# A fused attention and feed-forward kernel: the bias that counts kept scores, and the ends of both feed-forward stages, rewritten

## The edit

In attention the bias of the count is exactly minus the least kept score (before: a value one step nearer to zero, by a maximum of two products), plus a large number where the 31st and 32nd candidates are equal. The expected count is corrected by what ACT gives as the sign of zero, which one ACT instruction finds at the start. In `feed_forward` the output norm of the last group runs on DVE alone, its rounding is interleaved tile by tile with its quantisation, its turned rows use two PSUM banks and leave in two DMAs, and all rows in `scratch_qT` begin 32 elements in instead of 1. In `bit_feed_forward` the weight casts move from ACT to DVE and POOL, ACT rounds all 8 pieces of the last block but one, the scale of the last block is spread and copied at other places in the order, and the last output rows go to PSUM banks that the first matmul has left.

```diff
-                nc.gpsimd.memset(expected[:], float(G - 2 * TOP)).then_inc(s["expected_set"], 1)
+                nc.gpsimd.memset(zeros[:], 0.0).then_inc(s["zeros_set"], 1)
+                nc.gpsimd.memset(expected[:], float(G - 2 * TOP + 1))
+                pool.drain()
+                pool.wait_ge(s["zero_signed"], 1)
+                nc.gpsimd.tensor_tensor(expected[:], expected[:], sign_of_zero[:], ALU.subtract).then_inc(s["expected_set"], 1)
...
                     for h in heads:
-                        least = tops[:, b, h, TOP - 1:TOP]
-                        nc.vector.tensor_scalar(margin[:, h:h + 1], least, -1.0 - 2.0 ** -23, 2.0 ** -80, ALU.mult, ALU.add)
+                        nc.vector.tensor_scalar(tied[:, h:h + 1], tops[:, b, h, TOP - 2:TOP - 1], tops[:, b, h, TOP - 1:TOP], 2.0 ** -100, ALU.subtract, ALU.is_lt)
                     dve.drain()
                     for h in heads:
-                        least = tops[:, b, h, TOP - 1:TOP]
-                        last = nc.vector.tensor_scalar(below[:, h:h + 1], least, -1.0 + 2.0 ** -24, margin[:, h:h + 1], ALU.mult, ALU.max)
+                        last = nc.vector.tensor_scalar(below[:, h:h + 1], tied[:, h:h + 1], BEYOND, tops[:, b, h, TOP - 1:TOP], ALU.mult, ALU.subtract)
                     last.then_inc(s["below_ready"], 1)
...
+                act.wait_ge(s["zeros_set"], 1)
+                nc.scalar.activation(sign_of_zero[:], zeros[:], ACT.Sign, bias=zeros[:, 0:1]).then_inc(s["zero_signed"], 1)
                 act.wait_ge(s["tmask_ready"], 1)
                 nc.scalar.preload_act_table_set("natural_log_exp_and_others")
...
-                    nc.gpsimd.tensor_tensor(x[:], x[:], rows["b_norm_out"][:].unsqueeze(1).broadcast_to([P, QUAD, D]), ALU.add)
+                    last = nc.gpsimd.tensor_tensor(x[:], x[:], rows["b_norm_out"][:].unsqueeze(1).broadcast_to([P, QUAD, D]), ALU.add)
+                    if g == QUADS - 1:
+                        last.then_inc(s["x_shifted"], 1)
+                        return
...
                 last_g = QUADS - 1
-                add_hidden(last_g)
-                out_moments(last_g)
-                normalise_out(last_g)
-                x_moments(last_g)
+                v = nc.vector
+                at = [xt[:, last_g % RING, k] for k in range(QUAD)]
+                dve.wait_ge(s["second_done"], FC * QUADS)
+                dve.wait_ge(s["biased"], QUADS)
+                for k in range(QUAD + 1):
+                    if k < QUAD:
+                        v.tensor_tensor(at[k], acc[:, k, :], at[k], ALU.add)
+                    dve.drain()
+                    if k:
+                        v.bn_stats(stats["out"][:, k - 1, :], at[k - 1])
+                moments("out")
+                inverse_root("out", last_g)
+                dve.wait_ge(s["x_shifted"], 1)
+                for i in range(QUAD + 3):
+                    if i < QUAD:
+                        v.tensor_scalar(at[i], at[i], mv["out"][:, i, 0:1], rstd["out"][:, i:i + 1], ALU.subtract, ALU.mult)
+                    if 1 <= i < QUAD + 1:
+                        v.tensor_tensor(at[i - 1], at[i - 1], rows["g_norm_out"][:], ALU.mult)
+                    if 2 <= i < QUAD + 2:
+                        v.tensor_tensor(x[:, i - 2], x[:, i - 2], at[i - 2], ALU.add).then_inc(s["x_ready"], 1)
+                    if 3 <= i:
+                        v.bn_stats(stats["x"][:, i - 3, :], x[:, i - 3])
+                    dve.drain()
+                moments("x")
                 normalise_x(last_g)
                 find_steps(last_g)
-                round_x(last_g)
-                quantise_x(last_g)
+                for k in range(QUAD):
+                    v.tensor_scalar(at[k], at[k], steps[:, k:k + 1], ROUND, ALU.mult, ALU.add)
+                    dve.drain()
+                    dve.wait_ge(s["q_turned"], QUAD * (last_g - 1) + k + 1)
+                    v.tensor_scalar(q[:, k], at[k], ROUND, None, ALU.subtract).then_inc(s["q_ready"], 1)
+                dve.drain()
...
-                    nc.scalar.activation(qT[:, :, k * P:(k + 1) * P], fl[1][:].bitcast(BF16)[:, 0:D].rearrange("p (c t) -> p c t", t=P),
+                    nc.scalar.activation(qT[:, :, k * P:(k + 1) * P], fl[k % 2 if g == QUADS - 1 else 1][:].bitcast(BF16)[:, 0:D].rearrange("p (c t) -> p c t", t=P),
                                          ACT.Copy).then_inc(s["qT_ready"], 1)
                     if k == 0:
                         act.wait_ge(s["rowstep_stored"], 16 * (g + 2))
                         act.dma_start(dram["rowstep"][QUAD * P * g + 1:QUAD * P * (g + 1) + 1].rearrange("(k p) -> p k", p=P), rowstep[:, g % 2],
                                       allow_slow_non_contiguous=True).then_inc(s["rowstep_stored"], 16)
-                    if k == QUAD - 1:
+                    if g == QUADS - 1 and k % 2:
+                        act.wait_ge(s["qT_ready"], QUAD * g + k + 1)
+                        half = slice((k - 1) * P, (k + 1) * P)
+                        act.dma_start(dram["qT"][:, :, MARGIN + QUAD * P * g + (k - 1) * P:MARGIN + QUAD * P * g + (k + 1) * P], qT[:, :, half]).then_inc(s["qT_stored"], 16)
+                    elif k == QUAD - 1:
                         act.wait_ge(s["qT_ready"], QUAD * (g + 1))
-                        act.dma_start(dram["qT"][:, :, QUAD * P * g + 1:QUAD * P * (g + 1) + 1], qT[:]).then_inc(s["qT_stored"], 16)
+                        act.dma_start(dram["qT"][:, :, MARGIN + QUAD * P * g:MARGIN + QUAD * P * (g + 1)], qT[:]).then_inc(s["qT_stored"], 16)
...
-                    if k:
+                    if k and g < QUADS - 1:
                         pe.wait_ge(s["qT_ready"], n)
+                    elif k:
+                        pe.wait_ge(s["qT_ready"], n - 1)
                     elif g + 2 < QUADS:
                         pe.wait_ge(s["film_read"], QUAD * (g + 3))
                     for c in range(DC):
-                        last = nc.tensor.transpose(fl[1][:].bitcast(BF16)[:, c * P:(c + 1) * P], q[:, k, c * P:(c + 1) * P],
+                        last = nc.tensor.transpose(fl[k % 2 if g == QUADS - 1 else 1][:].bitcast(BF16)[:, c * P:(c + 1) * P], q[:, k, c * P:(c + 1) * P],
...
-    BY_ACT, LAST_BY_ACT = 5, 3
+    BY_ACT = [5] * (BLOCKS - 2) + [JC, 3]
...
+        out_at = [[op[k % 2] for k in range(QUAD)] for n in range(BLOCKS)]
+        out_at[BLOCKS - 2][2:] = hp[0][:, 0, :], hp[0][:, 1, :]
+        out_at[BLOCKS - 1][:2] = hp[1][:, 0, :], hp[1][:, 1, :]
...
-                    sp.dma_start(qin[:, :, 0:w], dram["qT"][:, :, STEP * n:STEP * n + w]).then_inc(s["q_in"], 16)
+                    sp.dma_start(qin[:, :, 0:w], dram["qT"][:, :, MARGIN - 1 + STEP * n:MARGIN - 1 + STEP * n + w]).then_inc(s["q_in"], 16)
...
                 spread(1)
+                for k in range(2, HID // BANK):
+                    pool.wait_ge(s[f"w1_in{k}"], 16)
+                    nc.gpsimd.tensor_copy(W1q[:, :, k * BANK:(k + 1) * BANK], raw_w1[:, :, k * BANK:(k + 1) * BANK]).then_inc(s["w1_late"], 1)
...
-                    for j in range(BY_ACT, JC):
+                    for j in range(BY_ACT[n], JC):
                         quantise(n, j)
...
+                dve.wait_ge(s["w1_in1"], 16)
+                v.tensor_copy(W1q[:, :, BANK:2 * BANK], raw_w1[:, :, BANK:2 * BANK]).then_inc(s["w1_first"], 1)
...
                 high_x(0)
-                cast_w1(1)
                 act.wait_ge(s["taps_in"], 32)
                 for i in range(ALL + ROUND_AT):
-                    if i == 1 or i == 3:
-                        cast_w1((i + 3) // 2)
...
-                    if i % JC == SCALE_AT % JC and SCALE_AT <= i < ALL + SCALE_AT:
+                    if i % JC == SCALE_AT % JC and SCALE_AT <= i < ALL:
                         copy_scale((i - SCALE_AT) // JC)
+                    if i == ALL + ROUND_AT - JC - 1:
+                        copy_scale(BLOCKS - 1)
...
-                    if half == 0 and QUAD * n + k >= 2:
+                            pe.wait_ge(s["late_quantised"], JC - BY_ACT[n])
+                    if half == 0 and n == BLOCKS - 1 and k >= 2:
+                        pe.wait_ge(s["y_ready"], QUAD * (n - 1) + k - 1)
+                    elif half == 0 and (n == BLOCKS - 1 or n == BLOCKS - 2 and k >= 2):
+                        pe.wait_ge(s["tapped"], ALL)
+                    elif half == 0 and QUAD * n + k >= 2:
                         pe.wait_ge(s["y_ready"], QUAD * n + k - 1)
                     for f in range(JC * half, JC * (half + 1)):
-                        last = nc.tensor.matmul(op[k % 2][0:r, :], lhsT=gq[:, n % 2, f, r * k:r * (k + 1)], rhs=W2q[:, f, :], start=(f == 0), stop=(f == FC - 1))
...
+                        last = nc.tensor.matmul(out_at[n][k][0:r, :], lhsT=gq[:, n % 2, f, r * k:r * (k + 1)], rhs=W2q[:, f, :], start=(f == 0), stop=(f == FC - 1))
...
-                    if i % JC == SCALE_AT % JC and SCALE_AT <= i < ALL + SCALE_AT:
+                    if i == ALL + 2:
```

(62 more changed lines are left out.)

## The computation

```python
scores = einsum('bthd,bghd->bhtg', Q, K) / sqrt(32)         # 4 heads, 3202 keys
topv, topi = top_k(scores, 32)
probs = softmax(topv, -1)
attn = zeros_like(scores).at[..., topi].set(probs)
c_t = einsum('btg,bgd->btd', attn.mean(axis=1), ctx @ Wv)
...
h = layernorm(xt, g_ffn, b_ffn)
xt = xt + gelu(h @ W1 + b1) @ W2 + b2
x = x + layernorm(xt, g_norm_out, b_norm_out)

def act_quant(x):
    scale = 127.0 / clip(max(abs(x), axis=-1, keepdims=True), 1e-5)
    return clip(round(x * scale), -128, 127) / scale
# bit_linear quantises its input rows with act_quant, its weight to -1, 0, 1 times a mean
y = layernorm(x)
h = silu(depthwise_conv1d(bit_linear(y, w1), conv_w, conv_b))   # 3 taps, 2048 channels
x = x + bit_linear(h, w2)
```

## The kernel as it stood

| | |
|---|---|
| median of 3 runs | 4056.52 us (4056.28 to 4060.28) |
| the profiled execution | 4056.96 us, its span 4054.9 us |
| PE busy | 3206.8 us (79%) |
| DVE busy | 2984.8 us (74%) |
| ACT busy | 2264.6 us (56%) |
| POOL busy | 1599.8 us (39%) |
| mean granted TensorE clock | 0.876 of full speed |

### One profiled run, no edit

The page is one execution under the profiler, slowest core; times in us unless marked ns, Lnnn a source line. Parts: engine busy times, 40 slices in busy tenths (PEclk is TensorE's granted clock), DMA queues, the critical chain, the costliest instruction groups (busy, mean ns, idle before and its releaser), DMA issues. The chain is left out here.

```text
span 4054.9 us, 54374 instructions
## 1 busy us (share of the span) xinstructions
PE 3206.8 (79%) x17201; PEld 2132.2 (53%) x17201; DVE 2984.8 (74%) x7379; ACT 2264.6 (56%) x2920; POOL 1599.8 (39%) x1275
## 2 busy tenths in 40 slices
PE   7545858778887578777987787589999999948997
PEld 3222424444443344445755555367777777746774
DVE  7789999999999999985569997434444433458996
ACT  4575858888887798971123333133333333247784
POOL 0024635666555465565300000013333233217774
PEclk9757878888888788888998998799999999979998
DMA  8700000000000000002213333644344443330111
GB/s 315 264 21 8 10 7 10 12 10 10 12 10 9 8 10 12 10 5 91 81 45 87 91 88 85 179 124 131 120 127 130 128 130 99 99 95 31 56 49 58
DMA packets 262671, 290.52 MB, mean 72 GB/s; under 512 B 53788, under 2 KB 175790, under 8 KB 261364
## 3 DMA queue, kind: packets, MB, share of 16 engines
q1 hardware_dynamic: 241112, 254.05, 21.2%
q10 hardware_dynamic: 18236, 18.34, 1.5%
q0 software_dynamic: 3040, 14.94, 0.9%
HBM read 218.82 MB, written 68.45 MB: 71 GB/s over the span
## 5 line engine op out<-in xcount | busy, mean ns | idle before, releaser
L1094 PE MATMUL up<-ctx,attnT 128*128 128x384 f32 (+1 forms) x1664 | 706.8, 580 | 41.9 <-ACT attnT L966 41.9
L1066 PE MATMUL score<-KT,q 64*128 64x512 f32 (+1 forms) x1792 | 391.7, 531 | 381.4 <-ACT S L928 278.5
L823 DVE MAX8 cand<-S 128x8 f32<-128x146 f32 (+1 forms) x2816 | 601.2, 294 | 58.4 <-ACT S L928 39.4
L782 POOL TENSOR_TENSOR S<-S 128x512 f32<-128x512 f32 (+1 forms) x224 | 424.5, 1928 | 351.3 <-DVE S L828 351.3
L1094 PEld LDWEIGHTS up<-ctx,attnT 128*128 128x128 f32 (+1 forms) x1664 | 362.1, 228 | 311.8 <-issue 150.1
L1066 PEld LDWEIGHTS score<-KT,q 64*128 64x128 f32 x1792 | 176.9, 241 | 585.3 <-ACT S L928 431.1
L828 DVE SCALAR_TENSOR_TENSOR S<-S,tops,E 128x3202 f32<-128x3202 f32 x128 | 472.8, 3756 | 14.6 <-ACT E L957 14.6
L928 ACT ACTIVATE S<-score 128x1024 f32<-128x1024 f32 (+1 forms) x448 | 402.8, 931 | 89.9 <-PE score L1066 89.2
L2166 DVE TENSOR_TENSOR ff_gelu<-ff_whole,ff_gelu 128x512 fp32r<-128x512 f32 x128 | 97.4, 761 | 427.1 <-ACT ff_gelu L2332 427.1
L935 ACT ACTIVATE E<-S,below 128x3202 bf16<-128x3202 f32 x128 | 379.6, 2966 | 38.7 <-DVE below L865 17.9
L957 ACT ACTIVATE E<-S,ebias 128x3202 f32<-128x3202 f32 x128 | 376.2, 2963 | 22.4 <-DVE S L828 12.3
(11 more groups left out here) (407 smaller groups left out, 6011.3 us busy)
## 6 DMA issues: line engine op xcount, KB each, us to landing
s_hankel<-scratch_K SPq DMA_DIRECT2D x128, 256.0 KB, 4.4
ff_w_low<-scratch_w1l SPq DMA_DIRECT2D x112, 256.0 KB, 2.7
ff_w_low<-scratch_w2l SPq DMA_DIRECT2D x112, 256.0 KB, 2.7
xt_prep<-in_x SPq DMA_DIRECT2D x8, 1024.0 KB, 7.5
scratch_xt<-xt_prep SPq DMA_DIRECT2D x8, 1024.0 KB, 7.4
next_prep<-in_ffn_w_t POOLq DMA_DIRECT2D x8, 1024.0 KB, 11.2
q<-scratch_qt SPq DMA_DIRECT2D x128, 64.0 KB, 1.9
mod_xt<-in_x_turned SPq DMA_DIRECT2D x32, 256.0 KB, 2.7
```

The lines of the kernel that those rows point to most:

```text
L782: nc.gpsimd.tensor_tensor(S[:, b, 0, chunk(j)], S[:, b, 0, chunk(j)], S[:, b, 1, chunk(j)], ALU.add).then_inc(s["summed01"], 1)
L823: nc.vector.max(cand[:, h, 8 * k:8 * k + 8], S[:, b, h, k * SEG:min((k + 1) * SEG, G)])
L1066: last = nc.tensor.matmul(score[bank(p, j)][:, e, 0:w], lhsT=q[at, b, part, h // 2, :], rhs=KT[at, h // 2, chunk(j)], start=(part == 0), s ...
L1094: last = nc.tensor.matmul(up[:, 0:DV], lhsT=attnT[0:w, e, c - 4 * g, :], rhs=ctx[0:w, c, :], start=(c == 0), stop=(c == GC - 1))
```

## Measured

The edit saved 1.3% of the run time.

| | before | after |
|---|---|---|
| median | 4058.4 us (4 runs, 4056.28 to 4061.32) | 4007.48 us (4 runs, 4004.6 to 4008.28) |
| ratio of the runs | | 0.9873, 95% interval 0.9856 to 0.989 |
| span of the profiled execution | 4054.9 us | 4002.8 us |
| DVE busy | 2984.8 us | 2965.5 us |
| mean granted TensorE clock | 0.876 | 0.885 |

The kernel is faster by 1.27% (51.5 us, worked out from the ratio); 4036 us was forecast, and the range ended at 4025.

The account below looks back on a forecast made before the run. Four places change, each bound by a different engine, with DVE mostly counting in attention. The sum was 4056.5 - 11 - 2 - 14.5 + 5 + 2 = 4036 us, range 4025 to 4047.

Parts of the forecast that it names:

- the argument from chance: Attention: with 22 segments and 8 candidates each, some three exact searches are expected, so all three were taken as needed and kept.
- more searches through ties: Attention, strongest opposing case: new test flags call the search once or twice more, 31.5 us each, 4067 or above; slower 0.04.
- The price of a search: Attention: each exact search costs about 31.5 us, nine DVE passes of 3.5 us.
- The new threshold operations: Attention on DVE: the first small operation reads a pointer, 209 against 149 ns; 7.7 us at most, 5 lost.
- The sign of zero at the start: Before the first scores: a table load and two small operations delay them, 2 us lost.
- The end of the GELU feed-forward: Serial tail of feed_forward: norm on DVE 1.7 us, interleaved rounding and two banks 2.4, last store 7; 11 gained.
- The shorter chain: Tail of feed_forward: norm on DVE saves about 1.7 us, interleaved rounding and two banks about 2.4.
- the store: End of feed_forward: half the last store, at another alignment, lands in 3 to 4 us instead of 10.6, saving 7.
- The start of the quantised feed-forward: Start of bit_feed_forward: ACT loses a cast of 1.9 us that delays its pieces; 2 us gained.
- The end of the kernel: End of bit_feed_forward: earlier last scale, PE no longer waits for DVE, ending near 4037 instead of 4051.3; 14.5 us gained.

## Afterwards

### Why the prediction was wrong

**The main cause.** The kernel took 4007.48 us where 4036 was forecast. An exact search of attention is nine passes of DVE over the 3202 scores of one head; it runs where the count of scores kept in some row comes out above 32. The kernel before ran three of them, and the forecast took all three as needed by the data. One was not. It was raised by a single score one step of the number format below the least kept one, which the old bias, itself one step too near to zero, put exactly on the threshold. With the old instructions untouched and only the test raised from "above 0" to "above 1", that search does not run, and the kernel takes 36.1 us less (ratio 0.9911); with the new attention code alone it takes 33.6 us less, with two searches in place of three, and with the new ends of the two feed-forward stages alone 17.8 us less, with three. The new bias is exactly minus the least kept score, so such a neighbour counts as below. The failed step is the argument from chance: about three searches were to be expected from 22 segments with 8 candidates each, three were seen, and so none was held to be false and the gain from a search that goes away was put at nothing. A count that agrees with an expectation says nothing of each event in it. The forecast even had the mechanism at hand, since the diff's one numerical effect is on scores within a step of the threshold, but it priced only the other side, more searches through ties.

**The price of a search** was taken as nine passes, 31.5 us. The stretch from the first to the last count is 35.5 us shorter without it (1554.4 to 1518.9 us, between the kernel before and the same one with only its test raised). DVE's own work is as forecast, 31.5 us of it; the rest is idle time, most of it the 2.66 us ahead of DVE's next instruction, which starts 34.97 us after the search began. ACT and POOL stand nearly idle meanwhile, and PE after its first 6.4 us of work.

**The new threshold operations** were forecast to lose 5 us, with 7.7 as the bound. DVE's busy time did grow (209 instead of 149 ns each, 7.3 us between two otherwise like kernels), but the stretch only by 3.2 us. The loop had slack that took up the rest: DVE's idle time ahead of its segment maxima, waiting for ACT's copies, went from 39.2 to 34.9 us between the same two kernels. **The sign of zero at the start** was forecast to cost 2 us, with a table load. It took 0.30 us on ACT and 0.20 on POOL and needed no load of its own; the first score matmul came 0.7 us later relative to the stage (201.56 - 186.41 against 200.25 - 185.81).

**The end of the GELU feed-forward** was forecast to gain 11 us and gained 4.1. The shorter chain is as forecast: norm on DVE and interleaved rounding bring the last store 4.07 us nearer (1.7 and 2.4 forecast). The failed term is the store: half the size, beginning 64 bytes in instead of 2, it was to save 7 us, and the time from the last store to the next stage went from 11.90 to 11.84. What holds it up is the small store just before it, the row steps, 2 KB in 512 writes of 4 bytes, issued 3.2 us ahead (4.7 us ahead before the change). With that store in 128 pieces of 16 bytes, and nothing else changed, the halves land in 2.7 us instead of 10.9 and the next stage begins 3.99 us after the last one is issued. Whether half the size or the other offset would gain anything by itself is not shown: the stores of the earlier groups landed in 4.7 to 7.3 us in the kernel before and in 3.3 to 6.5 us with the new offset, but also in 4.2 to 5.5 us at the old offset in the kernel with only its test raised. These earlier stores are issued some 18 us behind their row steps; the forecast read their times as those of a free queue and did not ask why the last one took 10.6. The Trainium skill's page "DMA: Bandwidth & Descriptors", section Specifications, gives 512 B as the least transfer for full rate and says that below it the engine reads, modifies and writes. In the traces here the price of the 4-byte writes falls on others: the 528 small packets themselves take 5.1% of the 16 DMA engines' time in 5 us (3567 to 3572 us, before), and the large stores behind them wait. Pieces of 16 bytes lie below 512 B too, and behind 128 of them no wait is seen. Whether the size of the pieces or their number decides, and why the stores behind them wait, is not shown by any run here.

**The start of the quantised feed-forward** was forecast to gain 2 us, as ACT loses a weight cast: the first scaling on POOL comes 1.8 us earlier in its stage (71.5 instead of 73.3 us).

**The end of the kernel** was forecast to gain 14.5 us and gave about 14.4 (16.2 for the stage less those 1.8), in the way that was forecast. The rounding of the last block but one ends no earlier with ACT than it had with POOL, once those 1.8 us are taken off; but the last scale is copied right behind it instead of behind 16 matmuls on PE, and with output rows in free PSUM banks PE no longer waits for VectorE. Its last 128 matmuls run without a break where it had idled for 11.8 us.

With the search, the store and the small operations put right the sum lands near the measured time: 4036 us less 35.5 for the search, plus 7 for the store, and less 3 for the overpriced small operations is 4004.5, against 4007.48 measured.

### What to carry to other kernels

Where a kernel has a rare and costly branch, count its runs in the trace and ask of each one what raised it: here three tiles in 32 took such a branch, and one run less of it was worth 35.5 us, twice as much as all rescheduling. Where a false alarm raises the flag by less than a real case does, as here by 1 instead of 2, raising the bound of the test by one unit tells them apart with no other instruction changed. When the last transfer of a stage lands far more slowly than its sisters, look at what was issued a few microseconds before it rather than at its own size and alignment.

### What was not expected of the hardware

A 2 KB store to DRAM in 512 pieces of 4 bytes delays what follows. The DMA activity of the changed kernel from 3532.7 to 3548 us, in 40 slices of 0.38 us (busy tenths, then GB/s):

```profile
DMA  0024000799029099999388299476847873000000
GB/s 0 0 2 4 0 0 0 224 276 114 0 11 66 0 11 7 4 7 4 5 4 5 5 19 16 8 32 20 31 48 92 130 142 83 8 0 0 0 0 0
```

The first half of the turned rows starts at 224 to 276 GB/s and then falls, but for one slice, to 0 to 32 GB/s until about 3543.8 us, 11 us after the small store was issued, with the engines shown as busy for much of it. With 16-byte pieces the same stretch (3529.4 to 3537 us, slices of 0.19 us) has two clean bursts:

```profile
DMA  0000030000000029999400008999700000000000
GB/s 0 0 0 0 0 11 0 0 0 0 0 0 0 0 89 307 280 294 296 114 0 0 0 3 259 291 286 299 232 11 0 0 0 0 0 0 0 0 0 0
```

The hold may not be confined to the queue of the small store. Late in the same stage of the kernel before (3516.2 to 3534.4 us), three loads of 256 KB on SyncE's queue in the 18 us after the row steps of the last group but one took 6.6 us in the median (2.7 over the whole stage) and one of 1 MB took 11.5 us (the same load ahead of the first row steps took 5.8 us); that the row steps caused those too was not tried.
